# Rotary features as even and odd halves of the partitions, without the swapped projection

### What does this kernel compute?

```python
def _rotate(t, cos, sin):
    te = t[..., 0::2]
    to = t[..., 1::2]
    re = te * cos + to * sin
    ro = -te * sin + to * cos
    return jnp.stack((re, ro), axis=-1).reshape(t.shape)
...
q = jnp.einsum('bmd,ed->bme', x, w_q)
k = jnp.einsum('bmd,ed->bme', x, w_k)
...
q_rot = _rotate(q, cos, sin)
k_rot = _rotate(k, cos, sin)
scores = jnp.einsum('bqd,bkd->bqk', q_rot, k_rot) / jnp.sqrt(jnp.asarray(d, x.dtype))
```

### What was edited?

The rows of the query and key weights are reordered by the host: the 64 even features come first, the 64 odd ones behind them. The scores are sums over features, so the same order in both leaves them as they are. The swapped projections are left out. The sine product is made by two instructions of 64 partitions each: they read one half of the partitions and write the other. The query and key of one half sequence now share one score slot, that of the scores that come next, where the four results of before used both slots.

```diff
     theta = np.float32(10000.0 ** (-2.0 * (np.arange(D // 2) - 1.0) / D))
     ang = np.arange(L, dtype=np.float32)[:, None] * theta.astype(np.float32)[None, :]
     ang = ang.astype(np.float64)
-    co = np.repeat(np.cos(ang), 2, axis=1).T
-    si = np.repeat(np.sin(ang), 2, axis=1).T * np.where(np.arange(D) % 2, -1.0, 1.0)[:, None]
+    co = np.concatenate([np.cos(ang)] * 2, axis=1).T
+    si = np.concatenate([-np.sin(ang), np.sin(ang)], axis=1).T
     return np.ascontiguousarray(np.stack([co, si], 1).reshape(P, -1), np.float32)
 
 
...
             return a.rearrange(shape, **kw) if shape else a
 
         rope = part(2 * L, "p (a m) -> p a m", a=2)
-        wqk = part(4 * D, "p (a e) -> p a e", a=4)
+        wqk = part(2 * D, "p (a e) -> p a e", a=2)
         wvg = part(VGW)
         vsb = part(NT * D, "p (i d) -> p i d", d=D)
         negmax = part(NT)
...
                 eng.wait_ge(done[kind], n + 1 + (2 * B if kind == "t" else 0))
 
 
-        S_USES = [("pr", 0), ("pr", 1), ("s", 0)]
+        S_USES, S_SLOT = [], {}
+
+        def score_slot(use, slot):
+            S_USES.append(use)
+            S_SLOT[use] = slot % 2
+
+        score_slot(("pr", 0), 1)
+        score_slot(("s", 0), 0)
         for n in range(NT):
             for b, h in projections_at(n):
-                S_USES += [("pr", 4 * b + 2 * h + u) for u in range(2)]
+                score_slot(("pr", 2 * b + h), n + 1)
             if n + 1 < NT:
-                S_USES.append(("s", n + 1))
+                score_slot(("s", n + 1), n + 1)
             if n in FILT_AT:
-                S_USES.append(("f", FILT_AT.index(n)))
+                score_slot(("f", FILT_AT.index(n)), 0)
         LAST_S, seen = {}, {}
         for use in S_USES:
-            slot = {"s": use[1] % 2, "pr": (use[1] + 1) % 2, "f": 0}[use[0]]
+            slot = S_SLOT[use]
             LAST_S[use] = seen.get(slot)
             seen[slot] = use
 
...
 
             def project(b, h):
 
-                for u in (2 * h, 2 * h + 1):
-                    n = 4 * b + u
-                    slot = S[(n + 1) % 2]
-                    wait_scores_bank(("pr", n))
-                    for a in range(2):
-                        last = mm(slot[:, a, :], wqk[:, 2 * (u % 2) + a, :],
-                                  xT[:, b * L + 512 * (u // 2):b * L + 512 * (u // 2) + 512])
-                    last.then_inc(pr_full, 1)
+                wait_scores_bank(("pr", 2 * b + h))
+                for a in range(2):
+                    mm(S[S_SLOT["pr", 2 * b + h]][:, a, :], wqk[:, a, :],
+                       xT[:, b * L + 512 * h:b * L + 512 * h + 512]).then_inc(pr_full, 1)
 
             def scores(n):
                 b, i = n // J, n % J
...
                 before = LAST_S[use]
                 if before is not None:
                     kind, n = before
-                    pe.wait_ge(*{"pr": (rope_mul, 2 * n + 2), "s": (exp_done, n + 1), "f": (f_act, 3 * n + 1)}[kind])
+                    pe.wait_ge(*{"pr": (rope_mul, 6 * n + 6), "s": (exp_done, n + 1), "f": (f_act, 3 * n + 1)}[kind])
 
             def transpose_probs(n):
                 i = n % J
...
 
             def rotate(b, h):
 
-                def add(n):
-                    u = n % 4
-                    dve.wait_ge(rope_mul, 2 * (n + 1))
-                    o = qk[b % 2][:, u % 2, 512 * (u // 2):512 * (u // 2) + 512]
-                    tt(o, o, rtmp[:, n % 2, :], ALU.add).then_inc(rope_done, 1)
-
-                for u in (2 * h, 2 * h + 1):
-                    n = 4 * b + u
-                    c = slice(512 * (u // 2), 512 * (u // 2) + 512)
+                c = slice(512 * h, 512 * h + 512)
+                low, high = slice(0, P // 2), slice(P // 2, P)
+                slot = S[S_SLOT["pr", 2 * b + h]]
+                for a in range(2):
+                    n = 4 * b + 2 * h + a
                     dve.wait_ge(pr_full, n + 1)
                     if n >= 2:
                         dve.wait_ge(rope_done, n - 1)
-                    slot = S[(n + 1) % 2]
-                    tt(qk[b % 2][:, u % 2, c], slot[:, 0, :], rope[:, 0, c], ALU.mult).then_inc(rope_mul, 1)
-                    tt(rtmp[:, n % 2, :], slot[:, 1, :], rope[:, 1, c], ALU.mult).then_inc(rope_mul, 1)
-                    if u % 2:
-                        add(n - 1)
-                add(4 * b + 2 * h + 1)
+                    tt(qk[b % 2][:, a, c], slot[:, a, :], rope[:, 0, c], ALU.mult).then_inc(rope_mul, 1)
+                    for o, i in ((low, high), (high, low)):
+                        tt(rtmp[o, a, :], slot[i, a, :], rope[i, 1, c], ALU.mult).then_inc(rope_mul, 1)
+                for a in range(2):
+                    n = 4 * b + 2 * h + a
+                    dve.wait_ge(rope_mul, 3 * (n + 1))
+                    o = qk[b % 2][:, a, c]
+                    tt(o, o, rtmp[:, a, :], ALU.add).then_inc(rope_done, 1)
 
             def row_max(n):
                 dve.wait_ge(s_full, n + 1)
...
     a = {k: np.asarray(v) for k, v in inputs.items()}
     fw, iv = dft_matrices()
     wq, wk = a["L0_attn_w_q"], a["L0_attn_w_k"]
-    swap = np.arange(D) ^ 1
+    halves = np.concatenate([np.arange(0, D, 2), np.arange(1, D, 2)])
     args = {
         "x": a["L0_attn_x"],
         "cst": constants(),
...
         "fw": fw,
         "iv": iv,
         "pe": position_table(),
-        "wqk": np.concatenate([wq.T, wq[swap].T, wk.T, wk[swap].T], 1),
+        "wqk": np.concatenate([wq[halves].T, wk[halves].T], 1),
         "wvg": np.concatenate([a["L0_attn_w_v"].T, a["L0_ffn_wg"]], 1),
         "w0": a["L0_ffn_W"].transpose(2, 0, 1),
         "b0": a["L0_ffn_b"],
```

### What did one profiled run look like?

One profiled execution on the slowest core, in us unless ns is written; L12 is line 12 of the kernel. 1 busy time (PEld: TensorE's weight loads), 2 busy tenths in 40 slices (PEclk: granted clock), 3 DMA queues, 4 the chain that ended last, 5 costly groups with the idle time before them and its releaser, 6 DMA issues.

```text
span 486.3 us, 7803 instructions
## 1 busy us (share of the span) xinstructions
PE 366.2 (75%) x2302; PEld 299.7 (62%) x2302; DVE 289.6 (60%) x786; ACT 226.0 (46%) x551; POOL 235.4 (48%) x246
## 2 busy tenths in 40 slices
PE   0777588799988687949997888888877777766720
PEld 0652255687775456737996777777766766765620
DVE  4956555927746694584688993477538771334105
ACT  1452143344343226433342256434567676687714
POOL 2502666405665223026566666666657355365540
PEclk9996979999999976778998999999999999999975
DMA  9999999347221510001011563444322215322407
GB/s 216 263 250 315 155 158 166 56 116 267 84 61 44 142 44 1 0 14 43 29 34 42 135 204 113 138 135 140 114 66 61 58 36 176 111 76 81 121 10 255
DMA packets 64744, 55.05 MB, mean 113 GB/s; under 512 B 6819, under 2 KB 56683, under 8 KB 64446
## 3 DMA queue, kind: packets, MB, share of 16 engines
q1 hardware_dynamic: 57888, 41.71, 36.1%
q0 software_dynamic: 6656, 12.51, 8.9%
q10 hardware_dynamic: 158, 0.33, 0.4%
HBM read 30.44 MB, written 25.27 MB: 115 GB/s over the span
## 4 chain that ended last, share of the span: by engine, by line
PE 42%; issue 19%; ACT 12%; DVE 11%; DMA 7%; POOL 5%; SPq 2%; ACTq 1%; another core or an unknown queue 1%; POOLq 0%; DVEq 0%
PE psS L1139 17%; PE psO L1139 15%; PE psT L1139 6%; ACT hT L1100 6%; POOL slots L829 4%; DMA slots<-row,slot 3%; SPq L691 2%; ACT row L1000 1%; PE psT L1242 1%; ACT ring L1028 1%; DVE work L1698 1%; DMA work<-in_wvg 1%; POOL moe L839 1%; DMA work<-moe 1%; DMA xT<-moe 1%
## 5 line engine op out<-in xcount | busy, mean ns | idle before, releaser
L816 POOL DMA_INDIRECT slots<-row,slot x64 | 66.3, 1036 | 55.3 <-issue 31.7
L839 POOL DMA_INDIRECT moe<-ys,xs x61 | 61.1, 1002 | 61.9 <-issue 30.1
L1139 PE MATMUL psO<-ring,hT 128*128 128x128 f32 x320 | 45.2, 284 | 44.8 <-ACT hT L1100 36.8
L1139 PEld LDWEIGHTS psO<-ring,hT 128*128 128x128 f32 x320 | 38.7, 191 | 53.1 <-issue 53.1
L1100 ACT ACTIVATE hT<-psT,ring 128x128 f32<-128x128 f32 x160 | 45.6, 368 | 45.7 <-PE psT L1139 30.4
L1862 DVE TENSOR_TENSOR ys<-psO,ring 128x256 f32<-128x256 f32 x40 | 16.9, 423 | 75.1 <-PE psO L1139 60.3
L1028 ACT ACTIVATE ring<-w 128x642 f32 x80 | 55.8, 761 | 0.8 <-issue 0.5
L829 POOL DMA_INDIRECT slots<-row,slot x32 | 33.1, 1034 | 40.1 <-DVE slot L1527 19.8
L839 POOL DMA_INDIRECT moe<-ys,w x35 | 37.8, 1081 | 25.3 <-issue 15.7
L993 ACT ACTIVATE work<-psT 128x512 f32<-128x512 f32 (+3 forms) x32 | 16.5, 515 | 70.8 <-PE psT L1242 49.0
L1139 PE MATMUL psS<-work 128*128 128x512 f32 (+3 forms) x96 | 43.0, 561 | 6.4 <-DVE work L1691 5.0
(11 more groups left out here) (273 smaller groups left out, 752.4 us busy)
## 6 DMA issues: line engine op xcount, KB each, us to landing
slots<-xs SPq DMA_DIRECT2D x14, 516.0 KB, 13.2
mats<-in_iv SPq DMA_DIRECT2D x16, 256.0 KB
xs<-slots SPq DMA_DIRECT2D x61, 64.5 KB
w<-in_w SPq DMA_DIRECT2D x8, 321.0 KB
w<-slots SPq DMA_DIRECT2D x35, 64.5 KB
xres<-in_x SPq DMA_DIRECT2D x4, 512.0 KB, 9.4
moe<-xs SPq DMA_DIRECT2D x4, 512.0 KB, 10.3
mats<-in_fw SPq DMA_DIRECT2D x1, 2048.0 KB, 10.9
```

Of the source, the lines that this page charges most:

```text
L816: pool.indirect_dma_start(slots1[:, :], bass.IndirectOffsetOnAxis(ap=(slot1, slot2)[k][:, i:i + 1], axis=0), row[:, i, :], None, bounds_ch ...
L839: pool.indirect_dma_start(dst[:, :], bass.IndirectOffsetOnAxis(ap=row_slots[l][m][:, D:ROWW].bitcast(I32), axis=0), ys[:, n % UNROLL, :], ...
L1139: return pe.matmul(o, lhsT, rhs, start=start, stop=stop)
```

### What were the times without the change?

| | |
|---|---|
| median of 3 runs | 494.88 us (491.84 to 495.59) |
| profiled execution | 488.06 us, its span 486.3 us |
| TensorE busy | 366.2 us (75%), 2302 matmul records |
| VectorE busy | 289.6 us (60%) |
| ScalarE busy | 226.0 us (46%) |
| GpSimd busy | 235.4 us (48%) |
| granted TensorE clock, mean | 0.930 |

### What happened to the run time?

The kernel now needs 2.5% more time.

The kernel after took 504.76 us (median of 10 runs, 501.99 to 510.11) against 495.25 us (488.12 to 496.56) for the kernel before on the same chip: a ratio of 1.0248, 95% interval [1.0191, 1.0305]. It is slower, by 9.5 us by the medians and about 12 us by the ratio, where 496.2 us was forecast. The kernel before itself moves between two levels some 8 us apart from run to run, near 488 and 496 us, and the ratio here is to runs of both (mean 492.7 us), the ratios of the experiments to runs of the lower level alone, so that an experiment's ratio stands some 1% higher than this one for the same time.

What follows compares the result with a forecast made beforehand. No single engine was taken to bound the stretch; TensorE, VectorE and GpSimd's scatters take turns. Delays of about 1, 1 and 1.5 us, less about 1.7 at the first projection, gave +1 to +2: 496.2 us, range 491.5 to 500.5.

Steps and rivals of the forecast that it cites:

- halving the projection frees about 1.7 us of TensorE per rotation, and that this shows at the start: First-layer attention: half of eight matmul records (3.60 us) goes per rotation; about 1.7 us returns at the exposed first projection.
- half the partitions save nothing: VectorE's sine products in the rotation: running on half the partitions saves no time, since the length stays 512.
- the rotation costs 1.2 us more: VectorE in each rotation: eight operations instead of six, at about 0.60 us each, add about 1.2 us.
- the next scores start some 1.5 us later, because they share the slot with the projection: Rounds 4, 6, 12, 14, 20, 22: scores wait for all six products, not the first two, about 1.5 us later.
- the sum: Whole kernel: rounds 4 and 6 about +1, 12 and 14 +1, 22 +1.5, first projection 1.7 back: +1 to +2 us.
- the shared slot is the heart of it: Attention rounds with rotations: TensorE's saving does not simply reach the end, because the next scores use the projection's bank; some 1.5 us later.
- most of the slips hide behind GpSimd's sends of the experts' results: Attention until about 160 us: GpSimd's sends run back to back and hide much of the delay; round 22 stays exposed, about +1.5.
- The strongest way to the other side: Whole kernel: earlier routing start kept whole, later slips vanish in GpSimd's pace, about 493 us; faster by over 1% given 0.09.
- The chance of 0.16 for slower by over 1%: Whole kernel: probability given to a slowdown above 1%, beside 0.75 for within 1% and 0.09 for faster by over 1%.

### Why was the prediction wrong?

The main cause: each of the eight rotations got two more VectorE operations, and in the rounds of attention the scores, in the shared slot, and VectorE's row maximum both stand behind the rotation, so that the time falls on the path that sets the end. The kernel before with its sine products split in two, and nothing else changed, took 1.0224 of its time [1.0103, 1.0345]. The changed kernel with one sine product over all partitions in place of the two halves (it leaves out the crossing of the halves), in the same shared slot, took 1.0035 [1.0007, 1.0063]; with two whole ones it took 1.0274 [1.0182, 1.0366]; the change took 1.0248 [1.0191, 1.0305].

- **That halving the projection frees about 1.7 us of TensorE per rotation, and that this shows at the start: right.** The first projection takes 1.88 us in place of 3.60 and the first row maxima start 2.0 us earlier. But by itself it is worth nothing in the total: the halved projections with query and key in two slots and four whole products took 1.0017 [0.9977, 1.0057]. That kernel was 3.24 us ahead at the row maximum of round 13, 1.68 at that of round 20 and 3.09 at that of round 31. Most of that lead went at the start of the second layer's experts, 1.7 us of it while TensorE ran at a granted clock of 0.52 in place of 1.00.

- **That half the partitions save nothing: right. That the rotation costs 1.2 us more: mis-sized.** A product of 64 partitions took 0.69 us, as one of 128 does. But the products start 0.72 us apart and not 0.60, so the rotation took 5.6 us, against 3.8 without its wait before: 1.8 us more. The 0.72 comes with a change of the half of the partitions at which a product starts: in the kernel before with its sine products split, the lower half followed its cosine product by 0.60 us, and the upper half and the next cosine product each started when the one in front had ended.

- **That the next scores start some 1.5 us later, because they share the slot with the projection: right in kind, and too small.** In round 12 they started 5.41 us behind the projection, against 3.26 before: 2.15 us later. What was not in the sum at all is the clock: behind that wait the granted clock was 0.50, the lower level of 1.2 GHz, and the scores took 2.93 us in place of 1.45. After waits of 1.36 and 1.83 us (two slots; shared slot with four products) the same scores took 1.56 us; after 2.92 us (six whole products) they took 2.93. The Trainium skill has in TensorE: Matmul & The Clock Gate, section "Part 1: The HAM clock gate", that the clock goes by how busy the engine has been of late; the trace of round 12 agrees, with 0.98 in the wait and 0.50 behind it. Not every wait brought the lower clock: in round 4 the scores took 1.56 us at a clock of 1.00 behind a wait of 3.52 us. Together the row maximum of round 12 came 8.48 us behind the start of the projection, where it had been 6.05: 2.4 us in one round.

- **That the shared slot is the heart of it: only in part.** With the projection moved to the slot of the running round the scores hardly wait for products, 5.2 us in all against 31.8, and the kernel still took 1.0207 [1.0165, 1.0250]: VectorE then delays the row maximum by itself, 7.37 us behind the projection. With query and key in two slots the same VectorE work cost only 1.0103 [1.0030, 1.0175]. Sharing thus adds to what the two operations cost (0.9% over four whole products with two slots, at least 2.1% in the shared one), and it does not make the loss by itself: with four products the kernel with the shared slot took 1.0035, and 1.0017 with two slots.

- **That most of the slips hide behind GpSimd's sends of the experts' results: wrong, and the step that decides.** The sum came to +1 to +2 us; by the row maxima, 16 us were lost between round 3 and round 31. Rounds 4 and 6 lost 4.7 us where the sum had 1, rounds 12 and 14 with what stands behind them up to round 20 lost 7.2 where it had 1, and rounds 20 and 22 lost 4.0 where it had 1.5. The sends ran back to back before because the experts' sums came in time. A slip of the rounds is a slip of the experts too, since the same TensorE and VectorE queues run both: in the changed kernel the first send came 2.9 us later (114.41 against 111.49), and GpSimd then waited 3.10 us at 129.15 and 5.41 us at 146.22 for VectorE, where the same gaps were 0.77 before. Together these delays come to 9.9 us, and the last send was 9.6 us late. Round 20 was to hide behind a transfer of the experts' results, for which VectorE waited 3.24 us at 166.31 in the kernel before; that wait took up some 2.5 us (a row maximum 13.58 us late in front of it, a sum 11.12 us late behind it, at 177.43), but the last expert's sum had itself slid by 10.1 us (159.05 against 148.93), and the rotation of round 22 brought the slip back to 14. The sends thus passed the losses on.

- The strongest way to the other side, 493 us with all slips hidden, rested on that same step. The chance of 0.16 for slower by over 1% was far too small: it went by a sum that had 3.5 us for the six rounds with rotations, and they lost 16.

What stays open: how much of the 2.5% is the lower clock, since no run kept TensorE busy through the wait. An estimate from the traces: in rounds 6, 12, 14 and 20 the scores behind the rotation took 2.92, 2.93, 2.81 and 2.86 us, and in the kernel before with its sine products split 1.98, 1.56, 1.98 and 1.56 us, so some 4.4 of the 16 us, without the work that follows them. That products which change the half of the partitions start later was seen in the spacing, and no run showed that it moves the total.

### What carries over to other kernels?

Where one engine's work is taken out by adding operations to another, ask which of the two the next dependent step stands behind; here TensorE's halved projections were worth nothing in the total, and two small VectorE operations per rotation cost about 2%. A chain that runs without a gap is no cover for delays upstream of it when the delayed engines feed it: here GpSimd's sends passed the delays on. And a longer wait of TensorE can bring the lower clock to the work behind it (2.93 us for 1.45 in round 12), so it is not priced as idle time alone.

### What did the runs show of the hardware that was not expected?

Products that start at another half of the partitions than the one in front did not overlap with it: 0.72 us from start to start, against 0.60 for whole ones (also in the same PSUM bank). A product of 64 partitions took as long as one of 128, 0.69 us. In round 12 four score records took 1.56 us behind a wait of 1.83 us and 2.93 us behind one of 2.92 us, in kernels alike but for the number of products; the length of the wait does not decide alone, since in round 4 of the changed kernel four such records took 1.56 us behind a wait of 3.52 us.
